# An LSTM's fallback flag by one comparison and a count on TensorE, with Wh's squares moved inside ScalarE's order

### Which function is being tuned?

```python
# x: (8, 512, 256), h0 = cond_1024: (8, 256), Wx, Wh: (256, 1024), b: (1024,), all float32
xW = jnp.einsum('ntd,dg->ntg', x, Wx) + b
c0 = jnp.zeros_like(h0)

def step(carry, xw_t):
    prev_h, prev_c = carry
    a = xw_t + prev_h @ Wh
    i = jax.nn.sigmoid(a[:, :Hd])
    f = jax.nn.sigmoid(a[:, Hd:2 * Hd])
    o = jax.nn.sigmoid(a[:, 2 * Hd:3 * Hd])
    g = jnp.tanh(a[:, 3 * Hd:])
    next_c = f * prev_c + i * g
    next_h = o * jnp.tanh(next_c)
    return ((next_h, next_c), next_h)

(_, _), hs = jax.lax.scan(step, (h0, c0), jnp.swapaxes(xW, 0, 1))
return x + jnp.swapaxes(hs, 0, 1)
```

### What was edited?

Three squares' weights become limits, and the values stand unweighed in the same 13 columns as the errors. One comparison of the 13 columns with 13 limits makes ones where a value is within its limit. TensorE puts 128 in each of 13 columns of PSUM ahead of time and then subtracts the count of those within; the maximum of the 13 columns, written as an integer, is the flag. The four squares of Wh on ScalarE, of which one stood in the last sweep, one between the two halves of y and two behind them, stand now so: two in sweep 9, each behind the gates of a unit with c = 1, one in the last sweep and one between the halves of y.

```diff
+    squares_limits = sb("squares_limits", [P, C + 9 + C])
+    within = sb("within", [P, C + 9 + C])
+    ones = sb("ones", [P, C + 9 + C])
+    minus_ones = sb("minus_ones", [P, 1])
     worst_unit = sb("worst_unit", [P, C + 9 + C])
+    squares = worst_unit[:, EXTRA:EXTRA + 9]
+    BEYOND = bank(0, 0, 1)[0:1, 0:C + 9 + C]
...
+    def pe_beyond(pe):
+
+        pe.wait_ge(limits_made, 9)
+        pe.wait_ge(main.y_made, ROWS_B)
+        nc.tensor.matmul(BEYOND, ones[:, 0:1], ones[:, :], start=True, stop=False, skip_group_check=True)
+        pe.wait_ge(within_found, 1)
+        nc.tensor.matmul(BEYOND, minus_ones[:, :], within[:, :], start=False, stop=True,
+                         skip_group_check=True).then_inc(main.worst_turned, 1)
...
-    def dve_squares_weighed(dve):
-        dve.wait_ge(weights_made, 9)
+    def dve_within(dve):
+        dve.wait_ge(limits_made, 9)
         dve.wait_ge(wh_squared, 4)
         dve.wait_ge(x_most_found, BLOCKS)
         dve.wait_ge(squares_found, 1)
-        nc.vector.tensor_tensor(out=worst_unit[:, EXTRA:EXTRA + 9], in0=squares[:, :],
-                                in1=squares_weights[:, :], op=ALU.mult).then_inc(main.worst_found, 1)
+        dve.wait_ge(main.worst_found, C + 1)
+        nc.vector.tensor_tensor(out=within[:, :], in0=worst_unit[:, :], in1=squares_limits[:, :],
+                                op=ALU.is_le).then_inc(within_found, 1)
+
+    def dve_flag_of_beyond(dve):
+        dve.wait_ge(main.worst_turned, 1)
+        nc.vector.tensor_reduce(again[:, :], BEYOND, axis=AX.X, op=ALU.max).then_inc(main.flag_made, 1)
...
                 if following:
                     m, b, c = following
                     act_gates(act, main, m, b, c, m < CHEAP, m >= BY_TANH)
+                    if m == LOW_TO + 1 and c == 1:
+                        act_wh_squares(act, b)
...
                 if following == turns[-1]:
-                    act_wh_squares(act, 0)
+                    act_wh_squares(act, 2)
             act_y(act, main, 0)
-            act_wh_squares(act, 1)
+            act_wh_squares(act, 3)
             act_y(act, main, 1)
-            for n in range(2, 4):
-                act_wh_squares(act, n)
...
             dve_squares(dve)
-            dve_squares_weighed(dve)
-            dve_flag(dve, main, C + 2, slice(0, EXTRA + 9 + C), LIMIT * H_UP)
+            dve_within(dve)
+            dve_flag_of_beyond(dve)
...
             pe_wx_squares(pe)
-            pe_flag(pe, main)
+            pe_beyond(pe)
```

More of the change, by code:

```diff
@@ L1 @@
+import itertools
 from contextlib import ExitStack
@@ L132, in lstm_residual @@
     error = [sb(f"error{c}", [P, T]) for c in range(C)]
-    squares = sb("squares", [P, 9])
-    squares_weights = sb("squares_weights", [P, 9])
+    squares_limits = sb("squares_limits", [P, C + 9 + C])
+    within = sb("within", [P, C + 9 + C])
+    ones = sb("ones", [P, C + 9 + C])
+    minus_ones = sb("minus_ones", [P, 1])
     worst_unit = sb("worst_unit", [P, C + 9 + C])
     EXTRA = C
+    squares = worst_unit[:, EXTRA:EXTRA + 9]
     worst_row = sb("worst_row", [P, 1])
@@ L173, in lstm_residual @@
     starts_made = sem("starts_made")
-    weights_made = sem("weights_made")
+    limits_made = sem("limits_made")
+    within_found = sem("within_found")
     z_cleared = sem("z_cleared")
@@ L610, in dve_h0_square @@
         nc.vector.scalar_tensor_tensor(out=worst_unit[:, EXTRA + 9:EXTRA + 9 + C], in0=h0T[:, :],
-                                       scalar=LIMIT * H_UP * (H_UP / FP16_MOST) ** 2, in1=h0T[:, :], op0=ALU.mult,
+                                       scalar=(H_UP / FP16_MOST) ** 2, in1=h0T[:, :], op0=ALU.mult,
                                        op1=ALU.mult).then_inc(main.worst_found, 1)
@@ L728, in _ @@
                                     ALU.subtract).then_inc(starts_made, 1)
[L729 to L732, removed]
+            limits = C * [LIMIT * H_UP] + [H_UP ** 2 * CHANGE_SQUARES, 4.0 * CHANGE_SQUARES, PART_UP ** 2 * X_SQUARES]
+            limits += BLOCKS * [UP / PART_UP * FP16_MOST] + 4 * [WH_SQUARES] + C * [1.0]
+            at = 0
+            for limit, each in itertools.groupby(limits):
+                columns = len(list(each))
+                nc.gpsimd.memset(squares_limits[:, at:at + columns], limit).then_inc(limits_made, 1)
+                at += columns
+            nc.gpsimd.memset(ones[:, :], 1.0).then_inc(limits_made, 1)
+            nc.gpsimd.memset(minus_ones[:, :], -1.0).then_inc(limits_made, 1)
         @block.scalar
```

### Where does the old version spend its time?

The page is one execution under the profiler, slowest core; times in us unless marked ns, Lnnn a source line. Parts: engine busy times, 40 slices in busy tenths (PEclk is TensorE's granted clock), DMA queues, the critical chain, the costliest instruction groups (busy, mean ns, idle before and its releaser), DMA issues.

```text
span 110.3 us, 2020 instructions; the slowest of 8 cores (109.3 to 110.3 us)
## 1 busy us (share of the span) xinstructions
PE 87.1 (79%) x668; PEld 63.1 (57%) x668; DVE 100.0 (91%) x252; ACT 88.7 (80%) x221; POOL 4.1 (4%) x29
## 2 busy tenths in 40 slices
PE   5975994878889888898878988869678896579940
PEld 2443683557557575575656776656566684355830
DVE  0596579999999999999999999999999999998992
ACT  0693895788889888898899987878679999999860
POOL 7330000000000000000000000000000000000000
PEclk9999999999999999999999999999999999999996
DMA  2991920000000000000000000000000000000050
GB/s 63 179 270 60 296 85 0 0 9 3 0 0 0 0 0 6 0 0 0 0 0 6 3 0 0 0 0 6 0 0 3 0 0 0 6 0 0 0 191 3
DMA packets 1742, 3.27 MB, mean 30 GB/s; under 512 B 186, under 2 KB 708, under 8 KB 1732
## 3 DMA queue, kind: packets, MB, share of 16 engines
q1 hardware_dynamic: 1280, 2.36, 7.2%
q10 hardware_dynamic: 452, 0.79, 3.3%
HBM read 2.63 MB, written 0.52 MB: 29 GB/s over the span
## 4 chain that ended last, share of the span: by engine, by line
DVE 57%; ACT 19%; issue 12%; DMA 7%; PE 3%; SPq 1%; DVEq 0%
DVE cell L484 21%; DVE product L472 8%; DMA wx<-Wx 7%; DVE H_int L496 7%; ACT gates L408 6%; DVE H L500 5%; ACT gates L405 3%; ACT tanh_cell L429 3%; ACT forget L424 3%; DVE delta L525 3%; DVE delta L512 2%; PE Z L941 2%; ACT gates L411 2%; DVE low_change L570 1%; DVE delta L519 1%
## 5 line engine op out<-in xcount | busy, mean ns | idle before, releaser
L292 PE MATMUL Z<-delta,wh_round 128*128 128x256 f16 x352 | 46.1, 274 | 13.3 <-DVE delta L525 3.8
L292 PEld LDWEIGHTS Z<-delta,wh_round 128*128 128x128 f16 x352 | 31.6, 98 | 26.5 <-DVE delta L512 8.1
L405 ACT ACTIVATE gates<-Z 128x256 f32<-128x256 f32 (+1 forms) x52 | 19.9, 384 | 5.5 <-PE Z L292 3.5
L484 DVE TENSOR_TENSOR_SCAN cell<-gates,cell,product 128x256 f32<-128x256 f16 (+1 forms) x20 | 14.9, 744 | 0.1
L472 DVE TENSOR_TENSOR product<-gates 128x256 f16<-128x256 f16 (+1 forms) x40 | 13.5, 338 | 1.4 <-ACT gates L411 1.4
L411 ACT ACTIVATE gates<-Z 128x512 f16<-128x512 f32 x24 | 14.4, 598 | 0.5 <-PE Z L941 0.5
L429 ACT ACTIVATE tanh<-cell 128x256 f16<-128x256 f32 x24 | 10.0, 418 | 5.1 <-DVE cell L484 4.2
L429 ACT ACTIVATE tanh_cell<-cell 128x256 f32<-128x256 f32 x28 | 11.7, 419 | 3.0 <-DVE cell L484 2.3
L484 DVE TENSOR_TENSOR_SCAN cell<-gates,product 128x256 f32<-128x256 f16 (+1 forms) x20 | 13.7, 684 | 0.1
L414 ACT ACTIVATE gates<-Z 128x768 f32<-128x768 f32 x16 | 13.0, 812 | 0.0
L496 DVE SCALAR_TENSOR_TENSOR H_int<-gates,tanh 128x256 int16<-128x256 f16 x24 | 9.8, 410 | 0.5 <-ACT tanh L429 0.5
(11 more groups left out here) (92 smaller groups left out, 125.6 us busy)
## 6 DMA issues: line engine op xcount, KB each, us to landing
wh<-Wh SPq DMA_DIRECT2D x2, 512.0 KB, 5.1
wx<-Wx SPq DMA_DIRECT2D x2, 256.0 KB, 5.5
wx<-Wx ACTq DMA_DIRECT2D x2, 256.0 KB, 7.4
x_rows<-x SPq DMA_DIRECT2D x1, 256.0 KB, 3.1
x_rows<-x ACTq DMA_DIRECT2D x1, 256.0 KB, 5.4
out<-y_rows SPq DMA_DIRECT2D x1, 256.0 KB, 2.9
out<-y_rows SPq DMA_DIRECT2D x2, 128.0 KB, 2.2
b_rows<-b ACTq DMA_DIRECT2D x1, 4.0 KB
```

What stands on the lines that cost most here:

```text
L292: mm = nc.tensor.matmul(z_of(b, target, g), gate_w(w, k, g, target), moved, start=False, stop=True, skip_group_check=True)
L405: nc.scalar.activation(gate_of(tiles, b, c, G), z_of(b, c, G), ACT.Tanh, scale=DOWN).then_inc(s.gate_done[b][c], 1)
L484: nc.vector.tensor_tensor_scan(out=cell[c][:, t], data0=kept, data1=(product_16 if cheap else product)[c][:, t], initial=start, op0=ALU.mu ...
```

### How long did it take before?

| what | value |
|---|---|
| device time, median of 3 runs | 112.28 us (112.02 to 112.66) |
| span of the profiled execution, slowest core | 110.3 us (all cores 109.3 to 110.3) |
| VectorE (DVE) busy | 100.0 us, 91% |
| ScalarE (ACT) busy | 88.7 us, 80% |
| TensorE (PE) busy | 87.1 us, 79% |
| chain that ended last, by engine | DVE 57%, ACT 19%, issue 12%, DMA 7%, PE 3% |
| granted TensorE clock, mean of the slowest core | 0.992 |

### Did it help?

About level: a run takes 0.4% less time than it did.

The changed kernel takes 111.86 us (median of 22 runs) and the kernel before 112.22 us (22 runs); the ratio is 0.996 with a 95% interval of 0.9942 to 0.9978. The medians lie 0.36 us apart (112.22 - 111.86); the ratio and its interval stand for 0.45 us less (0.25 to 0.65 us).

A forecast was written before the change was run, and what follows sets the result against it. VectorE was taken to set the pace through the sweeps and into the flag. The flag's gain of about 0.55 us less 0.15 us for the moved squares gave 0.4 us less: 111.85 us, between 111.35 and 112.3 us.

The forecast's parts named there:

- What bounds the end: Behind the last sweep: VectorE runs through errors, maxima and flag, all engines end after it, so a shorter flag counts in full.
- The size of the flag's gain, 0.55 us: Flag at the kernel's end: 1.08 us of old steps replaced by about 0.52 us, a gain of about 0.55 us.
- the comparison with limits takes the place of the weighing and should cost the same: Ahead of the flag's last steps: comparing with limits was to cost the same as the weighing it replaces.
- The moved squares, 0.15 us: Sweep 9 on ScalarE: first square nearly free, second delays tanh_cell and H, costing VectorE 0.15 to 0.25 us; 0.15 us taken.
- The strongest way to the other side: Both moved squares delay VectorE in full, some 0.4 us each, and the flag's matmul equals the transpose: about 112.6 us.
- The squares at ScalarE's end: Two squares at ScalarE's end, moved into sweep 9: nothing was said to wait for them where they stood.
- The sum: Whole kernel: shorter flag and cost of moved squares together give 0.4 us less, 111.85 us.

### Why was the prediction right, and where two of its terms were off?

- **What bounds the end.** The step was that VectorE runs into the flag and that all engines end only after it, so a shorter flag counts in full. With the new flag alone the stretch from the squares' maximum to the end of the flag fell from 1.96 us to 1.40 us, and the kernel took 111.28 us against 111.9 us (ratio 0.9941). It held, and this is the main cause of the measured outcome: the flag is 0.55 us shorter. The mean span of the eight cores fell by 0.58 us in those runs. The last store of the changed kernel is issued at 105.84 us and lands some 2.1 us later, still ahead of the end of its span of 109.7 us.
- **The size of the flag's gain, 0.55 us.** It came out at 0.55 us (1.96 - 1.41), but the exact hit is luck, through errors that cancel. The step "the comparison with limits takes the place of the weighing and should cost the same" failed: the instruction takes 0.17 us as before, but it starts 0.10 us later, since one more wait stands behind the wait that is released last. With the two waits exchanged the comparison started after 0.68 us instead of 0.78 us and the flag's stretch was 1.31 us. Against it, TensorE was released in 0.06 us (from 107.69 to 107.75 us) and not in 0.14 us. The matmul took 0.20 us (0.15 to 0.25 us had been estimated from the 0.27 us of 128 columns), and the last maximum 0.16 us (0.17 us). The steps behind the comparison had been added up to 0.52 us and took 0.46 us. The old steps behind the weighing took 1.11 us and not 1.08 us, as the sum began at the first maximum and left out the 0.03 us in front of it. So the gain is 1.11 - 0.46 - 0.10 = 0.55 us.
- **A separate piece for a further wait.** The Trainium skill, Perfetto Trace Analysis, section "Identifying Dependency Chains", says that an instruction that waits on several engines may have separate semaphore instructions put in front of it for the further conditions. This case's trace agrees in that each wait stands as an instruction of its own, though here both waits are for VectorE's own results: the second piece on VectorE's queue, 0.05 us and 0.05 us of issue, is the whole 0.10 us.
- **The moved squares, 0.15 us.** The step was that one square costs what remains of its 0.61 us when ScalarE's idle time ahead of the next tanh (0.54 us and 0.26 us) and VectorE's slack ahead of H are taken off. That gave 0.35 us for the second tanh and up to 0.25 us for H, and 0.15 us was taken from the low end of 0.15 to 0.25 us. The traces show 0.10 us: the tanh was 0.23 us late, H was 0.13 us late, and a few hundredths were given back in the sweeps behind. The term that was too large is the tanh's delay. ScalarE started the square 0.11 us before the profile's end of the gates in front of it (80.74 against 80.85 us), and 0.61 - 0.26 - 0.11 = 0.24 us. With the squares moved and the old flag kept, the stretch up to the squares' maximum grew by the same 0.10 us. With both squares moved to sweep 11, where ScalarE has no such idle time, it grew by 0.97 us and the kernel took 112.3 us, slower than before. So the mechanism is right and the size was somewhat high. The timed runs with the squares moved and the old flag, 0.39% (0.11 to 0.66%) above the kernel before, show more than 0.10 us. In the ten of these twelve whose cores all had a clock of 0.98 or more, the mean span of the eight cores grew by 0.19 us (0.12 to 0.25 us), and what is above 0.12 us of it stays open.
- **The strongest way to the other side** was that both squares delay VectorE in full and the flag's matmul takes as long as the transpose. Neither happened in the change, but with the squares in sweep 11 the first half did: 0.97 us for the two, where 0.8 us had been named.
- **The squares at ScalarE's end.** They were said to be waited for by nothing. With them left there and the new flag, the last was summed at 106.73 us and the squares' maximum at 107.11 us: 0.4 us of slack. Moving them cost 0.10 us in the traces and bought nothing. The new flag without the move is the faster kernel in the traces.
- **The sum.** 0.4 us less was forecast and 0.45 us is what the traces show (0.55 - 0.10). The medians of the timed runs lie 0.36 us apart, and their ratio stands for 0.45 us (0.25 to 0.65 us).

### What carries over to other kernels?

At the end of a kernel, where every engine waits for one scalar, count the dependent steps rather than the elements: four small steps behind a weighing (1.11 us) became two behind a comparison (0.46 us). Here filler work fitted into an off-path engine only where that engine was idle right ahead of the step that the busy engine waits for. Read that idle time row by row or stretch by stretch: ScalarE's 80% over the whole span hides the difference between 0.10 us and 0.97 us, while in stretches of 6 us it was busy for 4.97 us around the second square of sweep 9 and for 5.94 us around those of sweep 11. And put the wait that is released last at the end of a list of waits, as the one behind it cost 0.10 us here.

### What did the runs show of the hardware that was not expected?

A wait whose condition has long been met isn't free when it stands behind the one that is released last: 0.10 us on VectorE's queue, on all eight cores.

ScalarE starts an activation before the end that the profile gives for the one ahead of it: 0.11 us in sweep 9 (the square at 80.74 us, the gates until 80.85 us). An idle time that is read from end to start is smaller by that than the work that fits into it.

TensorE's granted clock fell from full speed (2.4 GHz) to half (1.2 GHz) around the flag on some cores and not on others. TensorE had been idle for 2.04 to 2.05 us ahead of the old flag's transpose on all sixteen profiled cores that ran it, so the idle time alone doesn't tell when the clock falls: thirteen transposes took 0.27 us, and on two cores of the kernel before the clock stayed full to the end of the span. On one core of it the clock fell about 0.1 us into the transpose, which took 0.32 us (the flag of 2.00 us). On the two cores with a flag of 2.06 us, in the kernel with the moved squares and the old flag, it fell just ahead of it. These are TensorE's timeline and its windows of 1 us on the first of them (busy, count, clock, share of DMA engines, GB/s):

```profile
107.29 0.37 PE L381 MATMUL Z<-ident,worst_row 128*1 128x128 f32 x1 [2.05 <-DVE worst_row L622]
```

```profile
106.00:107.00 1.00, 0.00 (x0) 1.00 0.47 159
107.00:108.00 1.00, 0.37 (x1) 0.64 0.00 0
```

The transpose of 128 columns takes 0.37 us instead of 0.27 us there. With the new flag no core showed more than 1.41 us. Its matmul of 13 columns took no longer where the clock fell within it: with the new flag alone, core 2 had a clock of 1.00 in the first 0.10 us of the matmul and of 0.55 in the second, and with the squares in sweep 11 core 6 had 0.83 and 0.50, and both took 0.20 us as elsewhere. Ends of matmuls are modelled in the profile, but the maximum behind the matmul came no later either (flags of 1.40 and 1.41 us).

The matmul of 13 columns of 32-bit numbers is recorded as two passes, the transpose of 128 columns as one, and still the two passes together were the shorter (0.20 us against 0.27 us).
